# A four-network graph kernel: the first network's normalised rows are split into two f16 halves in SBUF and turned by a DMA transpose instead of by TensorE

## The chip, the cores and the metric

The kernel runs on one core of a Trainium2 chip. The metric is device time in microseconds (us) from one launch. The core has TensorE (PE, with its weight loads as PEld), VectorE (DVE), ScalarE (ACT), GpSimd (POOL) and SyncE (SP), which only issues DMAs and waits. Each engine works through its own list of instructions in order; semaphores hold them together.

## What is computed

Input are 64 graphs of 128 nodes with 256 features (x) and their adjacency matrices. Four small graph networks follow one another, each wrapped as `x = layernorm(x + network(x))`. The change touches the first network alone, which has three layers:

```python
for l in range(3):
    scores = leaky(si[:, :, None] + sj[:, None, :] + attn_b[l])   # si, sj = x @ attn_w[l] halves
    attn = softmax(where(mask, scores, -inf))
    h = layernorm(x + attn @ x, g1[l], beta1[l])
    x = layernorm(h + gelu(h @ W1[l] + b1[l]) @ W2[l] + b2[l], g2[l], beta2[l])
```

The matmuls of the feed-forward part are done in f16 with each operand split into a high and a low half (value = high + low); high x high, high x low and low x high are summed, which is nearly f32.

## The kernel before

The 64 graphs are 16 groups of 4 (`NG`, `G`), and three layers give 48 steps (`STEPS`), each a layer of one group. All of x stays in SBUF (`xs`). Nothing is planned at run time: each engine has a function `step(t, own)` that lists, by hand, its work in one step, and the pieces in it belong to different groups: in step t the feed-forward part is that of step t, the attention front (`gather`, `gathered`, `moments1`, `norm1`, `heads`) that of step t+1, the scores (`cols`, `bend`, `scores`, `exps`) that of step t+2, and the second normalisation (`residual2`, `moments2`, `norm2_end`, `gain2`) that of step t-1. Steps -1 to 5 and 34 to 47 are unrolled, steps 6 to 33 (12 to 33 on ACT and POOL) are a loop over pairs of steps. The first twelve steps also load masks and the other layers' weights; the last layer (t from 32, `LAST`) also starts the second network: `enter`, `moments3`, `root3`, `norm3` and some set-up. Behind the 48 steps come 18 `outer_step`s with networks two to four.

The names that matter here, with the lines of the profile:

- PE, per step: eight times `up` (L1004, 6 matmuls of 128x512 into one of three PSUM banks, `hid[HID[m]]`) and eight times `down` (L1017, 12 matmuls of 128x256, three places behind `up`); between them `gather` (L964, the attention sum), `spread` (L945), `heads` (L992, eight 128x128 f32 transposes of z into two PSUM banks, `agg`) and `turn` (L954).
- ACT: two GELU passes per m (L742, L744), `bend` (L705), `norm1` (L727, writes z), `heads` (L736, PSUM to the f16 high half in `ht`), `exps` (L713), `pt_copy` (L720).
- DVE: `gelu_low` (L1411), `cols` (L1342, eight products with a sum, both operands in SBUF, then L1346), `gathered` (L1386), `moments1` (L1368 to L1376), `drop` (L1398), `residual2` (L1421), `moments2` (L1433 to L1441), `scores` (L1353, L1357), `norm2_end` (L1464, four instructions in SBUF), `head_low` (L1405, the low half in `ht`).
- POOL: `root` (L476, a power -0.5), `mask_scores` (L541), `gain1` (L485 and L488, scale and shift z into `hb`), `gain2` (L495 and L498, scale and shift `z2` into `xs`), all of the gains 128x1024 f32 with two SBUF operands; `enter` (L507) in the last layer.

Three waits tie a step to the one before: `up(t, m=0)` on PE needs both halves in `ht`; `up(t, m)` needs the low GELU half of whichever m used its bank last; and `gathered(s)` on DVE, which overwrites z, needs `hb_ready` of step s-1, that is, the end of POOL's `gain1`:

```python
def gathered(s):
    wait(eng, hb_ready, s)
    wait(eng, ht_ready, KD * s)
    eng.wait_ge(rinv_ready, s + 1)
```

## Time and profile before

| | |
|---|---|
| median of 3 runs | 1756.19 us (1754.94 to 1762.08) |
| the profiled execution's own time | 1757.44 us |
| its span, first to last instruction | 1755.6 us |
| granted TensorE clock, mean | 0.979 of full speed |
| busy: PE, PEld, DVE, ACT, POOL | 1632.7, 1184.5, 1502.6, 1274.0, 929.8 us |
| share of the span | 93%, 67%, 86%, 73%, 53% |
| chain of work that ended last | PE 51%, ACT 18%, DVE 16%, issue 7%, POOL 5% |

Busy shares are means over stages. A matmul's end is modelled, and the next one starts before it, so a matmul row's duration is longer than its share of PE's time; the distance between starts is the better measure. A row of a timeline gives the start, the time, the engine, the line, the operation, what it writes and reads, and in brackets how long the engine stood idle before it and what released it. Where x4 stands, four like instructions in a row were merged.

### The profile page before, as it was taken

The page shows a single profiled execution, that of the slowest core. Times are in us where ns is not written, and L with a number is a line of the kernel's source. Part 1 is how long each engine was busy: PE and PEld are TensorE (multiplying, and loading weights), DVE is VectorE, ACT ScalarE, POOL GpSimd, SP SyncE. Part 2 cuts the span into 40 slices and gives each one's busy share as a digit, 9 for nine tenths or more (in the row PEclk, how much of TensorE's full clock was granted, in tenths as well). Part 3 has the DMA queues.
Part 4 walks back from the last instruction along what each step waited for, and adds up shares of the span by engine and source line. Part 5 has one row for each costly group of instructions (what it writes and reads, how often), then busy time and mean ns, then how long its engine had stood idle before and what let it go on. Part 6 is the DMA issues. An engine that isn't in the chain of part 4 may idle for free.

```text
span 1755.6 us, 34718 instructions
## 1 busy us (share of the span) xinstructions
PE 1632.7 (93%) x10748; PEld 1184.5 (67%) x10748; DVE 1502.6 (86%) x4607; ACT 1274.0 (73%) x2753; POOL 929.8 (53%) x650
## 2 busy tenths in 40 slices
PE   3999999999999999999998998997879999999995
PEld 2677666777776777777675666765566777777773
DVE  5788888898889888898889889899878989999873
ACT  3888887877777777877777776776646777777774
POOL 3366656654555445544565665667454445454442
PEclk8999999999999999999999999999999999999997
DMA  8301100010000000000100000000100010110001
GB/s 283 87 29 27 38 25 6 6 36 0 0 0 0 0 0 0 0 0 0 45 13 26 13 25 13 25 25 13 37 7 7 19 37 19 37 37 19 31 25 36
DMA packets 49750, 45.90 MB, mean 26 GB/s; under 512 B 2432, under 2 KB 48176, under 8 KB 49648
## 3 DMA queue, kind: packets, MB, share of 16 engines
q1 hardware_dynamic: 48384, 41.87, 7.9%
q0 software_dynamic: 400, 1.97, 0.3%
q8 instruction: 51, 0.84, 0.2%
q10 hardware_dynamic: 864, 0.81, 0.2%
q14 instruction: 51, 0.42, 0.1%
HBM read 36.25 MB, written 8.39 MB: 25 GB/s over the span
## 4 chain that ended last, share of the span: by engine, by line
PE 51%; ACT 18%; DVE 16%; issue 7%; POOL 5%; DVEq 1%; DMA 0%; ACTq 0%; POOLq 0%
PE bank L1004 18%; PE bank L1017 16%; DVE junk L1342 4%; PE bank L1078 3%; PE bank L1114 3%; ACT bank L744 3%; ACT gt L742 3%; PE bank L1068 2%; PE bank L964 2%; DVE z L1386 2%; ACT z L727 2%; DVE gt L1411 2%; POOL xin L614 2%; PE bank L992 2%; PE bank L1088 2%
## 5 line engine op out<-in xcount | busy, mean ns | idle before, releaser
L1017 PE MATMUL bank<-w2h,gt 128*128 (+1 forms) x3072 | 568.3, 273 | 0.0
L1004 PE MATMUL bank<-ht,w1h 128*128 128x512 f16 x1536 | 461.6, 382 | 41.5 <-DVE gt L1411 40.6
L742 ACT ACTIVATE gt<-bank,b1c 128x512 f16<-128x512 f32 x384 | 263.5, 686 | 239.0 <-PE bank L1004 238.2
L1017 PE MATMUL bank<-w2l,gt 128*128 (+1 forms) x1536 | 420.0, 273 | 0.0
L1017 PEld LDWEIGHTS bank<-w2h,gt 128*128 128x128 f16 x3072 | 302.2, 98 | 55.6 <-issue 0.3
L1411 DVE TENSOR_TENSOR gt<-bank,gt 128x512 f16<-128x512 f32 x384 | 259.4, 685 | 92.0 <-ACT bank L744 91.6
L476 POOL TENSOR_TENSOR rstd<-ve,half 128x4 f32<-128x4 f32 x96 | 97.8, 1019 | 394.4 <-DVE ve L1376 309.6
L1004 PE MATMUL bank<-ht,w1l 128*128 128x512 f16 x768 | 293.8, 383 | 0.0
L744 ACT ACTIVATE bank<-bank,b1c 128x512 f32<-128x512 f32 x384 | 252.8, 658 | 0.0
L1004 PEld LDWEIGHTS bank<-ht,w1h 128*128 (+1 forms) x1536 | 146.8, 98 | 154.5 <-DVE gt L1411 35.0
L1017 PEld LDWEIGHTS bank<-w2l,gt 128*128 128x128 f16 x1536 | 150.9, 98 | 43.6 <-issue 0.3
L1464 DVE TENSOR_SCALAR z<-z,mv,rstd 128x256 f32<-128x256 f32 x192 | 156.8, 876 | 2.3 <-POOL rstd L476 2.3
L1342 DVE SCALAR_TENSOR_TENSOR junk<-xs,aw 128x256 f32 (+1 forms) x384 | 142.5, 435 | 13.9 <-DMA ab<-in_L_gnn_attn_b 8.2
L495 POOL TENSOR_TENSOR xs<-z,g2b 128x1024 f32<-128x1024 f32 (+1 forms) x48 | 113.0, 2354 | 50.8 <-DVE z L1464 50.8
L1004 PEld LDWEIGHTS bank<-ht,w1l 128*128 (+1 forms) x768 | 75.7, 99 | 92.1 <-issue 2.6
L727 ACT ACTIVATE z<-z,drop,rstd 128x256 f32<-128x256 f32 x192 | 99.7, 596 | 30.1 <-DVE drop L1398 30.1
L488 POOL TENSOR_TENSOR hb<-hb,betab 128x1024 f32<-128x1024 f32 x48 | 116.9, 2436 | 5.5 <-POOL hb L485 3.3
L498 POOL TENSOR_TENSOR xs<-xs,beta2b 128x1024 f32<-128x1024 f32 (+1 forms) x48 | 113.1, 2357 | 5.7 <-POOL xs L495 3.5
L485 POOL TENSOR_TENSOR hb<-z,g1b 128x1024 f32<-128x1024 f32 x48 | 113.3, 2361 | 0.9 <-ACT z L727 0.8
L614 POOL TENSOR_TENSOR aw<-aw,w2l 128x1024 f32<-128x1024 f32 x16 | 55.9, 3491 | 75.9 <-ACT w2l L807 75.9
L964 PE MATMUL bank<-xs,pts 128*128 (+1 forms) x384 | 93.8, 388 | 0.7 <-ACT pts L720 0.7
L586 POOL TENSOR_SCALAR beta2b<-beta2b 128x4 f32<-128x4 f32 x48 | 14.1, 294 | 147.8 <-DVE beta2b L1486 147.5
(201 smaller groups left out, 3399.6 us busy)
## 6 DMA issues: line engine op xcount, KB each, us to landing
xs<-in_x SPq DMA_DIRECT2D x16, 512.0 KB, 4.6
xin<-in_x SPq DMA_DIRECT2D x16, 512.0 KB, 4.0
out<-xin SPq DMA_DIRECT2D x16, 512.0 KB, 3.2
adji<-in_adj SPq DMA_DIRECT2D x28, 256.0 KB, 3.7
xin<-in_L_gnn_W SPq DMA_DIRECT2D x8, 512.0 KB, 4.0
gt<-in_L_gnn_W SPq DMA_DIRECT2D x2, 1024.0 KB, 10.8
z<-in_adj SPq DMA_DIRECT2D x4, 256.0 KB, 10.3
aw<-in_L_gnn_attn_w ACTq DMA_DIRECT2D x1, 512.0 KB, 7.7
```

The costliest lines, as they stand in the source:

```text
L485: eng.tensor_tensor(out=hb[:, own, :, :], in0=z[:, :, :], in1=wide(g1b, l), op=ALU.mult)\
L488: eng.tensor_tensor(out=hb[:, own, :, :], in0=hb[:, own, :, :], in1=wide(betab, l), op=ALU.add)\
L498: eng.tensor_tensor(out=xs[:, slot, :, :], in0=xs[:, slot, :, :], in1=wide(beta2b, l), op=ALU.add)\
L727: ins = eng.activation(z[:, g, :], z[:, g, :], ACT.Identity, scale=rstd1[:, g:g + 1], bias=drop1[:, g:g + 1])
L742: eng.activation(gt[:, 0, m, :], hid[HID[m]][:, :], ACT.Gelu, scale=1.0 / WS, bias=b1c[:, l, m:m + 1]).then_inc(gh_done, 1)
L744: eng.activation(hid[HID[m]][:, :], hid[HID[m]][:, :], ACT.Gelu, scale=1.0 / WS, bias=b1c[:, l, m:m + 1]).then_inc(gelu_done, 1)
L964: eng.matmul(pair(agg, g), pts[:, g, :], xs[:, slot_of(s), g, :], start=True, stop=True)\
L1004: ins = eng.matmul(hid[HID[m]][:, :], w[:, l, k, m * 128:(m + 1) * 128], ht[own][:, a, k, :], start=(n == 0), stop=(n == 3 * KD - 1))
L1017: ins = eng.matmul(pair(ff, g), gt[:, a, k, g * N:(g + 1) * N], w[:, l, k, :], start=(k == 0 and a == 0 and w is w2h and g % 2 == 0), stop ...
L1342: eng.scalar_tensor_tensor(out=junk[:, a, :], in0=xs[:, slot, g, :], scalar=1.0, in1=aw[:, l, a * D:(a + 1) * D], op0=ALU.mult, op1=ALU.mu ...
L1411: eng.tensor_tensor(out=gt[:, 1, m, :], in0=hid[HID[m]][:, :], in1=gt[:, 0, m, :], op=ALU.subtract)\
L1464: ins = eng.tensor_scalar(z2[:, g, :], z2[:, g, :], mv2[:, g, 0:1], rstd2[:, g:g + 1], ALU.subtract, ALU.mult)
```

## The change

In the first network ACT now copies z, still in SBUF, as f16 into the first half of a new tile `zh`, and DVE writes the rest, z minus that half, into the second (`zl_ready`). One DMA transpose per step, issued by SP (the first two by ACT), turns the 128 x 2048 f16 tile in blocks of 128x128 into `ht`; `up(t, m=0)` waits for it (`ht_in`). PE's eight transposes, ACT's two and DVE's two PSUM reads go. `gain1` on POOL now waits for `zl_ready` and stands behind `gain2` in every step (before, only in the last layer); `norm2_end` on DVE stands behind `head_low`, ahead of `gelu_low(t, 4)`. The shift `drop1` is made by POOL in two instructions behind `root`, no longer by DVE. The ring of hidden banks `HID` is another. To make room, `junk` becomes a part of `zh`, so `cols` waits for the transpose of two steps before, and `edge` a part of `mask`.

```diff
-HID = (0, 1, 0, 2, 1, 0, 2, 1)
+HID = (0, 1, 2, 0, 1, 2, 0, 1)
...
+        zh = sb("zh", [128, 2, KD, G, 128], F16)
+        junk = zh[:, 0, :, :, :].rearrange("p k g n -> p (k g n)").bitcast(F32).rearrange("p (a d) -> p a d", a=2)
...
+            def turn_heads(s):
+
+                eng.wait_ge(zl_ready, s + 1)
+                eng.dma_start_transpose(ht[s % 2][:, :, :, :].rearrange("p a k (g n) -> p (a k g) n", n=N),
+                                        zh[:, :, :, :, :].rearrange("p a k g n -> p (a k g n)")).then_inc(ht_in, 16)
...
-            with eng.Fori(NG, STEPS) as s:
-                eng.wait_ge(x_stored, s - (NG - 1))
-                eng.sem_inc(x_ready, 1)
+            for t in range(NG - NG_FIRST, LAST + 1):
+                turn_heads(t + 1)
+                back_in_place(t)
...
+            def drop(s):
+
+                eng.tensor_scalar(minus1[:, :], mv1[:, :, 0], -1.0, None, ALU.mult).then_inc(minus1_ready, 1)
+                eng.wait_ge(minus1_ready, s + 1)
+                eng.wait_ge(rstd1_ready, s + 1)
+                eng.tensor_tensor(out=drop1[:, :], in0=minus1[:, :], in1=rstd1[:, :], op=ALU.mult)\
+                   .then_inc(drop1_ready, 1)
...
-                eng.wait_ge(z_ready, s + 1)
+                eng.wait_ge(zl_ready, s + 1)
                 wait(eng, ff_read, 2 * (s - 1))
                 eng.tensor_tensor(out=hb[:, own, :, :], in0=z[:, :, :], in1=wide(g1b, l), op=ALU.mult)\
...
                     root(var1_ready, rstd1_ready, ve1, rstd1, t + 1)
+                    drop(t + 1)
...
+                if there(t - 1):
+                    gain2(t - 1, layer(t - 1))
+                if there(t + 1):
+                    gain1(t + 1, layer(t + 1), 1 - own)
                 if ends:
-                    if there(t - 1):
-                        gain2(t - 1, layer(t - 1))
-                    if there(t + 1):
-                        gain1(t + 1, layer(t + 1), 1 - own)
                     root3(t - 2)
-                else:
-                    if there(t + 1):
-                        gain1(t + 1, layer(t + 1), 1 - own)
-                    if there(t - 1):
-                        gain2(t - 1, layer(t - 1))
...
+            def heads(s):
+
+                if there(s):
+                    eng.wait_ge(z_ready, s + 1)
+                    eng.activation(zh[:, 0, :, :, :].rearrange("p k g n -> p g k n"),
+                                   z[:, :, :].rearrange("p g (k n) -> p g k n", k=KD), ACT.Copy).then_inc(hth_done, 1)
...
                         norm1(t + 1)
+                        heads(t + 1)
                     if m == 4:
-                        heads(t + 1, 1 - own)
                         exps(t + 2)
...
-            def heads(s):
-                if there(s):
-                    eng.wait_ge(z_ready, s + 1)
-                    for k in range(KD):
-                        for g in range(G):
-                            ins = eng.transpose(agg[k][:, g * N:(g + 1) * N], z[:, g, k * 128:(k + 1) * 128],
-                                                ident[:, :])
-                        ins.then_inc(ht_ready, 1)
...
-                        eng.wait_ge(htl_done, KD * (t + 1))
+                        eng.wait_ge(ht_in, 16 * (t + 1))
...
-                    wait(eng, ht_ready, KD * s)
                     eng.wait_ge(rinv_ready, s + 1)
...
+            def head_low(s):
+                if there(s):
+                    eng.wait_ge(hth_done, s + 1)
+                    eng.tensor_tensor(out=zh[:, 1, :, :, :].rearrange("p k g n -> p g k n"),
+                                      in0=z[:, :, :].rearrange("p g (k n) -> p g k n", k=KD),
+                                      in1=zh[:, 0, :, :, :].rearrange("p k g n -> p g k n"),
+                                      op=ALU.subtract).then_inc(zl_ready, 1)
...
-                drop(t + 1)
...
                 gelu_low(t, 3)
+                if not isinstance(t, int) or t >= 0:
+                    head_low(t + 1)
+                norm2_end(t - 1)
...
-                else:
-                    norm2_end(t - 1)
-                if not isinstance(t, int) or t >= 0:
-                    head_low(t + 1, 1 - own)
```

Where the rows move, on the two engines of which the prediction speaks. POOL in one step of the middle steps, before: the two gains of the first normalisation (`hb`) stand ahead of those of the second (`xs`).

```order
L476 TENSOR_TENSOR rstd<-ve,half 128x4 [waits var1_ready]
L541 TENSOR_TENSOR v<-v,mask 128x512 [waits bent]
L476 TENSOR_TENSOR rstd<-ve,half 128x4 [waits var2_ready]
L485 TENSOR_TENSOR hb<-z,g1b 128x1024 [waits ff_read,z_ready]
L488 TENSOR_TENSOR hb<-hb,betab 128x1024 [waits hb_chain]
L495 TENSOR_TENSOR xs<-z,g2b 128x1024 [waits z2_ready]
L498 TENSOR_TENSOR xs<-xs,beta2b 128x1024 [waits x_chain]
```

POOL in the same step of the changed kernel (its own line numbers; L506 and L509 are the two that make `drop1`):

```order
L502 TENSOR_TENSOR rstd<-ve,half 128x4 [waits var1_ready]
L506 TENSOR_SCALAR minus<-mv 128x4
L509 TENSOR_TENSOR drop<-minus,rstd 128x4 [waits rstd1_ready,minus1_ready]
L575 TENSOR_TENSOR v<-v,mask 128x512 [waits bent]
L502 TENSOR_TENSOR rstd<-ve,half 128x4 [waits var2_ready]
L529 TENSOR_TENSOR xs<-z,g2b 128x1024 [waits z2_ready]
L532 TENSOR_TENSOR xs<-xs,beta2b 128x1024 [waits x_chain]
L519 TENSOR_TENSOR hb<-z,g1b 128x1024 [waits ff_read,zl_ready]
L522 TENSOR_TENSOR hb<-hb,betab 128x1024 [waits hb_chain]
```

The `hb` gains are now the last that POOL does in a step, and wait for a later event. DVE in the changed kernel, from the end of `scores` to the next step's `gathered` (L1435 is `gelu_low`, L1427 the new `head_low`, L1488 `norm2_end`, L1372 `cols`, L1415 `gathered`):

```order
L1387 TENSOR_REDUCE nm<-v 128x4 [waits score_chain]
L1435 TENSOR_TENSOR gt<-bank,gt 128x512 [waits gelu_done]
L1427 TENSOR_TENSOR zh<-z,zh 128x4x2x128 [waits hth_done]
L1488 TENSOR_SCALAR z<-z,mv,rstd 128x256 [waits rstd2_ready]
L1488 TENSOR_SCALAR z<-z,mv,rstd 128x256 x3
...
L1435 TENSOR_TENSOR gt<-bank,gt 128x512 [waits gelu_done]
L1372 SCALAR_TENSOR_TENSOR zh,sij<-xs,aw 128x256 [waits ht_in,cols_done,bent,x_ready]
L1372 SCALAR_TENSOR_TENSOR zh,sij<-xs,aw 128x256 [waits cols_done] x7
L1376 TENSOR_SCALAR si<-sij,ab 128x4 [waits cols_done]
L1392 RECIPROCAL rinv<-rs 128x4 [waits exp_done]
L1415 SCALAR_TENSOR_TENSOR z<-bank,rinv,xs 128x256 [waits agg_ready,rinv_ready,hb_ready]
```

Before, `norm2_end` came two `gelu_low` behind `scores` and `head_low` behind it; now `head_low` comes first and `norm2_end` right behind it.

## Rows read from the trace of the kernel before

**Rows 1.** Busy time by stretch (us): first twelve steps but one, middle steps, last layer.

```profile
core 0: us, PE busy (x) PEld busy (x) DVE busy (x) ACT busy (x) POOL busy (x), PEclk, DMA share, GB/s
72.20:350.40 278.20, 274.48 (x1898) 196.14 (x1897) 241.35 (x669) 231.28 (x445) 167.95 (x96) 1.00 0.08 22
350.40:893.00 542.60, 538.66 (x3698) 381.99 (x3697) 484.05 (x1344) 407.86 (x814) 281.36 (x155) 1.00 0.02 7
893.00:1231.80 338.80, 309.08 (x2049) 215.13 (x2048) 303.74 (x884) 244.08 (x492) 211.33 (x156) 0.97 0.07 20
```

**Rows 2.** Timeline of PE, one middle step: start us, us, engine, line, operation.

```profile
800.43 0.60 PE L1004 MATMUL bank<-ht,w1h 128*128 128x512 f16 x2 [0.29 <-DVE gt L1411]
...
807.38 1.04 PE L992 MATMUL bank<-ident,z 128*128 128x128 f32 x8
808.26 0.27 PE L1017 MATMUL bank<-w2h,gt 128*128 x1
...
817.82 0.59 PE L1004 MATMUL bank<-ht,w1h 128*128 128x512 f16 x2
```

**Rows 3.** Timeline of DVE, the same middle step and the start of the next.

```profile
802.41 0.15 DVE L1376 TENSOR_SCALAR ve<-mv 128x1 f32<-128x1 f32 x1
...
808.57 1.28 DVE L1411 TENSOR_TENSOR gt<-bank,gt 128x512 f16<-128x512 f32 x2
809.77 4.16 DVE L1464 TENSOR_SCALAR z<-z,mv,rstd 128x256 f32<-128x256 f32 x4
...
822.07 0.23 DVE L1346 TENSOR_SCALAR si<-sij,ab 128x4 f32<-128x4 f32 x1
...
826.97 0.15 DVE L1376 TENSOR_SCALAR ve<-mv 128x1 f32<-128x1 f32 x1
```

**Rows 4.** Timeline of POOL, the same middle step.

```profile
802.64 1.02 POOL L476 TENSOR_TENSOR rstd<-ve,half 128x4 f32<-128x4 f32 x1 [8.23 <-DVE ve L1376]
...
810.92 2.53 POOL L488 TENSOR_TENSOR hb<-hb,betab 128x1024 f32<-128x1024 f32 x1 [0.16 <-POOL hb L485]
```

**Rows 5.** Timeline of POOL in the last layer, where gain2 stands ahead of gain1.

```profile
1104.51 2.36 POOL L495 TENSOR_TENSOR xs<-z,g2b 128x1024 f32<-128x1024 f32 x1 [1.59 <-DVE z L1464]
...
1111.70 2.35 POOL L488 TENSOR_TENSOR hb<-hb,betab 128x1024 f32<-128x1024 f32 x1
...
1139.42 2.35 POOL L488 TENSOR_TENSOR hb<-hb,betab 128x1024 f32<-128x1024 f32 x1
```

**Rows 6.** Timeline of DVE in the last layer.

```profile
1103.06 1.37 DVE L1464 TENSOR_SCALAR z<-z,mv,rstd 128x256 f32<-128x256 f32 x4
...
1140.03 2.02 DVE L1342 SCALAR_TENSOR_TENSOR junk<-xs,aw 128x256 f32<-128x256 f32 x1
...
1144.51 0.45 DVE L1346 TENSOR_SCALAR si<-sij,ab 128x4 f32<-128x4 f32 x1
```

**Rows 7.** Timeline of ACT, the same middle step.

```profile
804.50 2.08 ACT L727 ACTIVATE z<-z,drop,rstd 128x256 f32<-128x256 f32 x4 [0.16 <-DVE drop L1398]
806.48 0.67 ACT L742 ACTIVATE gt<-bank,b1c 128x512 f16<-128x512 f32 x1
...
807.68 0.69 ACT L742 ACTIVATE gt<-bank,b1c 128x512 f16<-128x512 f32 x1
```

**Rows 8.** Groups of instructions: count, busy us, mean ns of one, idle before.

```profile
L688 ACT ACTIVATE w1h<-xin 128x1024 f16<-128x1024 f32 x4 | 4.2, 1057 | 0.1
L1296 DVE SCALAR_TENSOR_TENSOR w1l<-gt,g1c,w1h 128x1024 f16<-128x1024 f32 x2 | 2.5, 1276 | 0.0
L516 POOL TENSOR_SCALAR minus<-mv 128x4 f32<-128x4 f32 x16 | 4.2, 262 | 1.3
L520 POOL TENSOR_TENSOR drop<-minus,rstd 128x4 f32<-128x4 f32 x16 | 5.7, 354 | 1.3
```

**Rows 9.** DMA issues: what, queue, count, KB each, median us to landing.

```profile
out<-xin SPq DMA_DIRECT2D x16, 512.0 KB, 3.2
...
gt<-in_L_gnn_W SPq DMA_DIRECT2D x2, 1024.0 KB, 10.8
```

More of the change, by code:

```diff
@@ L137, in networks @@
         bs1, bs2 = last[:, 0:D], last[:, D:2 * D]
-        part0, part1, bpart0, bpart1 = (edge[:, i, :].bitcast(BF16) for i in range(4))
+        part0, part1, bpart0, bpart1 = (room1[:, 1472 + 128 * i:1600 + 128 * i].bitcast(BF16) for i in range(4))
         hot = mask[:, :, :, :].rearrange("p s g n -> p s (g n)")
@@ L413, in store, with back_in_place @@
                 eng.dma_start(out[s].rearrange("g n d -> n g d"), y[b][:, :, :]).then_inc(out_done[b], 16)
-            with eng.Fori(NG, STEPS) as s:
-                eng.wait_ge(x_stored, s - (NG - 1))
-                eng.sem_inc(x_ready, 1)
+            def back_in_place(t):
+                for s in range(NG if t == NG - NG_FIRST else NG + t - 2, NG + t - 1):
+                    eng.wait_ge(x_stored, s - (NG - 1))
+                    eng.sem_inc(x_ready, 1)
+            for t in range(NG - NG_FIRST, LAST + 1):
+                turn_heads(t + 1)
+                back_in_place(t)
             def load_x_again(g):
@@ L892, in step @@
                         norm1(t + 1)
+                        heads(t + 1)
                     if m == 4:
-                        heads(t + 1, 1 - own)
                         exps(t + 2)
+                        if isinstance(t, int) and t + 1 < ACT_TURNS:
+                            turn_heads(t + 1, 1 - own)
                     if m == 6:
@@ L961, in gather @@
                     eng.wait_ge(x_ready, s + 1)
-                    wait(eng, htl_done, KD * s)
+                    wait(eng, ln1_chain, (2 * G + 2) * (s - 1) + G)
                     for g in range(G):
@@ L985, in late_shift @@
                 ins.then_inc(shift_ready, 1)
-            def heads(s):
-                if there(s):
-                    eng.wait_ge(z_ready, s + 1)
-                    for k in range(KD):
-                        for g in range(G):
-                            ins = eng.transpose(agg[k][:, g * N:(g + 1) * N], z[:, g, k * 128:(k + 1) * 128],
-                                                ident[:, :])
-                        ins.then_inc(ht_ready, 1)
             def up(t, l, own, m):
@@ L1338, in cols @@
                     wait(eng, bent, s)
+                    wait(eng, ht_in, 16 * (s - 1))
                     for g in range(G):
@@ L1391, in moments1 @@
                 if there(s):
+                    wait(eng, drop1_ready, s)
                     moments(z, st1, mv1, ve1, ln1_chain, (2 * G + 2) * s, var1_ready)
-            def drop(s):
+            def head_low(s):
                 if there(s):
-                    eng.wait_ge(rstd1_ready, s + 1)
-                    eng.scalar_tensor_tensor(out=drop1[:, :], in0=mv1[:, :, 0], scalar=-1.0, in1=rstd1[:, :],
-                                             op0=ALU.mult, op1=ALU.mult).then_inc(drop1_ready, 1)
-            def head_low(s, own):
-                if there(s):
-                    for k in range(KD):
-                        eng.wait_ge(hth_done, KD * s + k + 1)
-                        eng.tensor_tensor(out=ht[own][:, 1, k, :], in0=agg[k][:, :], in1=ht[own][:, 0, k, :],
-                                          op=ALU.subtract).then_inc(htl_done, 1)
+                    eng.wait_ge(hth_done, s + 1)
[3 more added lines that the diff above has]
+                                      op=ALU.subtract).then_inc(zl_ready, 1)
             def gelu_low(t, m):
@@ L1505, in hots, with outer_cols @@
                     ins.then_inc(hot_ready, 1)
-            def outer_cols(s, graphs=range(G)):
+            def outer_cols(s, graphs=range(G), scrap=junk):
                 if inside(s):
@@ L1674, in step @@
                     shift(0, 0, ff[0])
-                    head_low(0, 0)
+                    head_low(0)
                 gelu_low(t, 2)
@@ L1683, in step @@
                         first_mask(g)
-                if ends:
-                    norm2_end(t - 1)
                 gelu_low(t, 3)
+                if not isinstance(t, int) or t >= 0:
+                    head_low(t + 1)
+                norm2_end(t - 1)
                 if fronts:
@@ L1693, in step @@
                     moments3(t - 2)
-                else:
-                    norm2_end(t - 1)
-                if not isinstance(t, int) or t >= 0:
-                    head_low(t + 1, 1 - own)
                 gelu_low(t, 5)
```

45 lines of the change are left out of this document (29 added, 16 removed).

## The prediction

> **What bounds the kernel now.** I read the busy times by stretch first, then one step on each engine, then the last layer, because it already has a part of the new order.
>
> [rows 1] cut the span at starts of `gather`. Each step issues 168 matmuls, so the 3698 of the second line are 22 steps (t = 12 to 33): 542.6 us, or 24.66 us a step, with PE busy 538.7 us of them. The first line holds 11 steps (t = 1 to 11) in 278.2 us, the third 12 intervals of the last layer in 338.8 us, where PE is idle for 30 us. So TensorE's own list sets the pace over most of the 48 steps, at the upper level of its clock (granted 1.00, 2.4 GHz, in the first two stretches and 0.97 in the third). The eighteen outer steps behind them are not touched.
>
> Within a step [rows 2] PE stands still once, 0.29 us ahead of an `up` that waits for a low GELU half. The eight transposes of z take from 807.38 to 808.26, 0.88 us. A reader who stops here sees a gain of 0.88 us a step.
>
> But other lists are nearly as full: DVE is busy 484.1 of 542.6 us [rows 1]. And DVE and POOL hinder each other. The four instructions of `norm2_end` take 4.16 us in a middle step, from 809.77 [rows 3]; in the last layer, with POOL waiting, the same four take 1.37 us [rows 6]. In the middle step `gain1` runs beside them; its second instruction ends at 810.92 + 2.53 = 813.45 [rows 4], and `norm2_end` ends at 813.93. In the last layer a single `cols` instruction takes 2.02 us from 1140.03 [rows 6], and ends just behind POOL's `gain1`, at 1139.42 + 2.35 = 1141.77 [rows 5]; eight of them, the first's wait aside, then take up to 1144.51, 2.74 us. So a DVE instruction with its operands in SBUF waits out a whole POOL gain. An instruction of DVE that reads PSUM, as `gelu_low` does, is not on that list.
>
> **What the change does, part by part.** PE loses the 0.88 us. ACT trades two PSUM copies for one of 128x1024 to f16 in SBUF; the nearest row has just that form, 1.06 us [rows 8]. DVE trades two subtractions for one of 128x1024; nearest is L1296, 1.28 us, f16 out of f32 with two SBUF operands [rows 8]. `drop1` costs POOL 0.26 + 0.35 us [rows 8] behind `root`, where it had been one tiny DVE instruction; DVE gets about 0.1 us back. `norm2_end` no longer meets `gain1`, so its 4.16 us become 1.37 us. That looks like a gift of 2.8 us to DVE, but on DVE that time was cover: PE waited for none of it.
>
> The price is where the gains go. Up to now `gain1` ran early in the step, with half a step to spare before the next `gathered`. Now its order is head_low, `norm2_end`, `gain2`, `gain1`, and POOL's list has nothing between. So both ends of it lie on a circle: `cols` of the next step, which DVE can't pass, waits out `gain1`; behind `cols` come `gathered` and `moments1`; behind them `root`, `drop1`, `norm1`, ACT's copy, `head_low`, `norm2_end`, and the gains again. A step cannot be shorter than this circle. Its parts:
>
> - `gain2` and `gain1`, back to back: from 1104.51 to 1111.70 + 2.35 = 1114.05 [rows 5], 9.54 us.
> - What is left of `cols` behind the last gain, and up to L1346: 2.74 us for eight, 2.40 us if one slips in between the two instructions of `gain1`, as one of `norm2_end` does in the middle step.
> - From L1346 to the end of the first variance: 822.07 to 826.97 + 0.15 [rows 3], 5.05 us.
> - From that variance (802.41 + 0.15 = 802.56) to `gelu_low(t, 3)`: 6.01 us as it stands (808.57) [rows 3], 5.9 us without `drop`. ACT's side of the same way: `root` ends at 802.64 + 1.02 = 803.66 [rows 4], the two new POOL instructions and hand-offs bring 804.6, `norm1` 2.08, the copy 1.06, GELU of m = 3 1.20 (806.48 to 807.68) [rows 7]: 809.0, so 6.4 us.
> - `gelu_low` 0.64 (half of 1.28), `head_low` 1.28, `norm2_end` 1.37, and 0.08 us to POOL (1103.06 + 1.37 to 1104.51): 3.37 us.
>
> The sum is 9.54 + 2.40 + 5.05 + 5.9 + 3.37 = 26.3 us at least and 9.54 + 2.74 + 5.05 + 6.4 + 3.37 = 27.1 us at most. I take 26.7 us: ACT's side, since the longer one counts, and one `cols` that slips in (26.76 us). Against 24.66 us that is 2.04 us more in every middle step, although PE has 0.88 us less to do; PE will wait instead, at the first `down` of a step (for `residual2`) and at `up` of m = 0 (for a low GELU half).
>
> The other two stretches: 11 first steps at 26.7 us are 293.7 us, 15.5 us over 278.2; the masks and late halves that POOL has there fit into the 5 us of `gathered` and `moments1`. In the last layer the circle exists already (`gain2` ahead of `gain1`, `cols` waiting at their tail), so it gets longer only by what is put into it: `head_low` 1.28 us, less what DVE's `drop` costs it now. I take 1.2 us for 12 intervals, 14 us, with 0 and 2 us as ends.
>
> **The transpose itself** has no row. Its time is bounded by the 3.2 us in which a 512 KB tile lands that leaves SBUF, and by 10.8 us for 1 MB [rows 9]. It is nearest to the first, since it moves 512 KB in one issue: some 4 us. It may start when `head_low` ends; `up` of m = 0 comes 9.25 us behind the start of `gelu_low(t, 3)` in the old order (808.57 to 817.82) [rows 2, 3], less 0.64 and 1.28 for what comes first, so some 7 us are free, and some 2.5 us more where PE waits on the circle anyway. At 4 us it is hidden and costs nothing; nothing else is due on SP's queue in the middle steps. At 10.8 us it would cost 10.8 - 9.5 = 1.3 us a step. The Trainium skill, "VectorE: DVE Perf Modes", section "The three transpose paths", speaks against this part: it puts one 128x128 block at 390 ns on TensorE and 1309 ns on the DMA crossbar and advises TensorE where PSUM will do. This trace has a block on TensorE at 0.11 us (0.88 by eight); no row here shows the crossbar. Sixteen blocks at the page's figure, one behind the other, would be an estimated 20.9 us.
>
> **Sum.** 22 x 2.04 = 44.9, with 15.5 and 14: 74 us on the profiled execution's 1757.44 us, 1832 us. That execution lies 1.25 us above the median of the three runs, which is nothing here. With 26.3 and 27.1 us, and 0 and 2 us in the last layer, the case runs from 36 + 11 + 0 = 47 to 54 + 20 + 24 = 98 us, so 1804 to 1856 us.
>
> **The rivals.**
> - *PE stays the bound* (faster). `cols` gets through ahead of `gain1`, or waits only for the tail of one gain, as in the step of [rows 6]. Then a step loses 0.88 us; the 0.29 us wait is not won, since the new `HID` has a reuse at distance two at m = 0 where the old one had it at m = 2. 48 x 0.88 = 42 us less: 1715 us. For it: PE is busy 99% of the middle steps. Against it: it needs the gains to end some 3 us earlier than the rows above let them.
> - *Both about cancel*: the circle is there but 1.5 us shorter than its rows sum up to, and 25.2 us in the middle steps are balanced by the last layer: 1757 us, no change.
> - *The transpose is too long.* From some 9.5 us on, `up` of m = 0 waits for it in every step. At 10.8 us that is 1832 + 46 x 1.3, about 1892 us. The page's block time would do this much more strongly: 20.9 us are 13.9 us beyond the 7 free ones, less PE's 0.88 us, in 46 steps, an estimated 2356 us.
>
> **Chances.** The circle 0.68, PE the bound 0.19, no change 0.05, a transpose too long 0.08. The predicted time is that of the first. A range that leaves out the last case must reach down to the faster one: 1712 to 1862 us; the likeliest case's own range is 1804 to 1856 us. A measurement of this kernel tells 0.5% from no change, so: faster 0.19, same 0.05, slower 0.76.
>
> **What would show it.** Right: middle steps of 26 to 27 us; PE idle some 3 us in each; two `cols` of a step over 0.6 us, one of them over 2 us, beside L522; `norm2_end` at 0.4 us each; transposes that land before PE asks. Wrong: `cols` at 0.42 us throughout, `up` of m = 0 waiting for a DMA, or steps of 24 us.

## The result and the profile after

The changed kernel takes 1833.06 us (median of 4 runs, 1830.4 to 1834.46), the kernel before in the same comparison 1756.75 us: a ratio of 1.0427, 95% interval 1.0411 to 1.0444. The prediction was 1832 us. The total came out, and so did the circle of waits behind it; three of the smaller terms did not, and their errors happened to cancel.

Busy time by stretch in the changed kernel, cut at starts of `gather` as in [rows 1] (first eleven steps, 22 middle steps, last layer, then what lies ahead of them and behind them; columns as there):

```profile
77.20:376.30 299.10, 269.60 (x1809) 183.98 (x1810) 234.02 (x652) 230.75 (x434) 170.34 (x117) 1.00 0.17 39
376.30:965.20 588.90, 531.59 (x3521) 362.58 (x3520) 474.91 (x1299) 406.24 (x792) 286.61 (x200) 0.99 0.12 26
965.20:1307.50 342.30, 295.20 (x1953) 201.97 (x1952) 318.84 (x861) 243.69 (x480) 220.20 (x181) 0.98 0.17 38
0.00:77.20 77.20, 37.52 (x202) 26.01 (x202) 40.99 (x112) 36.14 (x75) 24.14 (x28) 0.82 0.75 220
1307.50:1828.20 520.70, 469.24 (x2883) 361.87 (x2881) 429.12 (x1590) 354.51 (x925) 247.22 (x222) 0.97 0.09 27
```

The middle steps take 588.9 / 22 = 26.77 us where they took 24.66. PE is now busy for 531.6 of 588.9 us, before for 538.7 of 542.6: it has less to do and waits. No engine is full any more, so something that runs through several of them sets the pace.

One middle step on PE. The same instruction, `up` of m = 0, opens two steps 26.73 us apart; between them the first `down` waits for `residual2`:

```profile
829.94 0.60 PE L1035 MATMUL bank<-ht,w1h 128*128 128x512 f16 x2 [0.95 <-DVE gt L1435]
...
843.40 0.27 PE L1048 MATMUL bank<-w2h,gt 128*128 x1 [2.02 <-DVE z L1445]
...
856.67 0.60 PE L1035 MATMUL bank<-ht,w1h 128*128 128x512 f16 x2 [0.94 <-DVE gt L1435]
```

The same step on POOL, from the last instruction of one `gain1` to that of the next:

```profile
832.10 2.36 POOL L522 TENSOR_TENSOR hb<-hb,betab 128x1024 f32<-128x1024 f32 x1 [0.17 <-POOL hb L519]
842.11 1.02 POOL L502 TENSOR_TENSOR rstd<-ve,half 128x4 f32<-128x4 f32 x1 [7.65 <-DVE ve L1406]
...
843.42 0.20 POOL L509 TENSOR_TENSOR drop<-minus,rstd 128x4 f32<-128x4 f32 x1
...
851.47 2.35 POOL L529 TENSOR_TENSOR xs<-z,g2b 128x1024 f32 x1 [3.63 <-DVE z L1488]
...
858.81 2.35 POOL L522 TENSOR_TENSOR hb<-hb,betab 128x1024 f32<-128x1024 f32 x1 [0.17 <-POOL hb L519]
```

And on DVE, with `norm1` and the copy on ACT after it:

```profile
831.40 0.82 DVE L1372 SCALAR_TENSOR_TENSOR zh<-xs,aw 128x256 f32 x1
832.15 2.59 DVE L1372 SCALAR_TENSOR_TENSOR zh<-xs,aw 128x256 f32 x1
...
836.97 0.23 DVE L1376 TENSOR_SCALAR si<-sij,ab 128x4 f32<-128x4 f32 x1
...
841.88 0.15 DVE L1406 TENSOR_SCALAR ve<-mv 128x1 f32<-128x1 f32 x1
...
847.98 0.69 DVE L1435 TENSOR_TENSOR gt<-bank,gt 128x512 f16<-128x512 f32 x1
848.59 1.22 DVE L1427 TENSOR_TENSOR zh<-z,zh 128x1024 f16<-128x1024 f32 x1
849.72 1.38 DVE L1488 TENSOR_SCALAR z<-z,mv,rstd 128x256 f32<-128x256 f32 x4
```

```profile
843.66 2.08 ACT L757 ACTIVATE z<-z,drop,rstd 128x256 f32<-128x256 f32 x4 [2.89 <-POOL drop L509]
845.76 1.06 ACT L765 ACTIVATE zh<-z 128x1024 f16<-128x1024 f32 x1
```

Read them as one loop. `cols` (L1372) starts at 831.40, is let through once in the gap between POOL's two instructions (0.82 us), and is then held for 2.59 us, until 834.74; POOL's L522 ends at 832.10 + 2.36 = 834.46. From there on every part of the circle can be read off and set beside its forecast:

| part of the circle | forecast | here |
|---|---|---|
| rest of `cols` after the last gain, up to L1376 | 2.40 | 834.46 to 836.97: 2.51 |
| to the end of the first variance | 5.05 | 836.97 to 842.03: 5.06 |
| root, drop, `norm1`, copy, GELU, to `gelu_low(t, 3)` | 6.4 | 842.03 to 847.98: 5.95 |
| `gelu_low`, `head_low`, `norm2_end`, hand-off to POOL | 3.37 | 847.98 to 851.47: 3.49 |
| `gain2` and `gain1` | 9.54 | 851.47 to 861.16: 9.69 |
| sum | 26.76 | 26.70 |

The transpose is a row of the DMA issues (name, queue, count, median us to landing):

```profile
ht<-zh SPq DMA_TRANSPOSE x46, 4.3
```

It lands in 4.3 us, and among the waits of the middle steps there is none of PE for a DMA. The Trainium skill, "VectorE: DVE Perf Modes", section "The three transpose paths", has 1309 ns for one 128x128 block on this path, which for sixteen in a row made an estimated 20.9 us. The measurement decides: sixteen blocks in one issue take 4.3 us, 0.27 us a block.

### The profile page after: what moved, and what is told of

Same layout as the page of the kernel before. It is cut to its first block and busy times, and to the rows that moved or that the text cites. A ratio compares the mean times of both kernels' runs of the same rounds, so it can differ in the third digit from the quotient of the medians.

```text
span 1828.2 us, 33833 instructions
## 1 busy us (share of the span) xinstructions
PE 1603.1 (88%) x10364; PEld 1136.4 (62%) x10364; DVE 1497.9 (82%) x4511; ACT 1271.3 (70%) x2705; POOL 948.5 (52%) x746
## 5 line engine op out<-in xcount | busy, mean ns | idle before, releaser
L1435 DVE TENSOR_TENSOR gt<-bank,gt 128x512 f16<-128x512 f32 x384 | 263.1, 686 | 177.8 <-ACT bank L782 177.6
L1372 DVE SCALAR_TENSOR_TENSOR zh<-xs,aw 128x256 f32 (+1 forms) x384 | 232.6, 666 | 16.6 <-DMA ab<-in_L_gnn_attn_b 8.2
L1048 PEld LDWEIGHTS bank<-w2l,gt 128*128 128x128 f16 x1536 | 150.7, 98 | 44.9 <-issue 0.8
L522 POOL TENSOR_TENSOR hb<-hb,betab 128x1024 f32<-128x1024 f32 x48 | 115.4, 2404 | 5.5 <-POOL hb L519 3.4
L1415 DVE SCALAR_TENSOR_TENSOR z<-bank,rinv,xs 128x256 f32<-128x256 f32 x192 | 79.8, 477 | 15.7 <-DVE rinv L1392 8.8
```

Source lines behind the costliest of these rows:

```text
L522: eng.tensor_tensor(out=hb[:, own, :, :], in0=hb[:, own, :, :], in1=wide(betab, l), op=ALU.add)\
L1048: ins = eng.matmul(pair(ff, g), gt[:, a, k, g * N:(g + 1) * N], w[:, l, k, :], start=(k == 0 and a == 0 and w is w2h and g % 2 == 0), stop ...
L1372: eng.scalar_tensor_tensor(out=junk[:, a, :], in0=xs[:, slot, g, :], scalar=1.0, in1=aw[:, l, a * D:(a + 1) * D], op0=ALU.mult, op1=ALU.mu ...
L1435: eng.tensor_tensor(out=gt[:, 1, m, :], in0=hid[HID[m]][:, :], in1=gt[:, 0, m, :], op=ALU.subtract)\
```

## The experiments

Two questions were open: whether the circle is closed by the way a running gain holds `cols`, or only by the wait of `gathered` for `gain1`'s result; and whether the transpose, the new ring, TensorE or POOL's order carries the price. Lengths in the table are distances between starts of `gather`, in us; "middle" is one of 22 steps.

| kernel | first 11 steps | middle | last layer | median | ratio to before, 95% interval |
|---|---|---|---|---|---|
| before | 278.2 | 24.66 | 338.8 | 1756.75 | 1 |
| after | 299.1 | 26.77 | 342.3 | 1833.06 | 1.0427 (1.0411 to 1.0444) |
| e1_gain1_first | 322.4 | 26.20 | 342.7 | 1838.7 | 1.0471 (1.0448 to 1.0495) |
| e2_cols_from_psum | 277.1 | 24.21 | 326.5 | 1740.33 | 0.9906 (0.9881 to 0.9931) |
| e3_gain1_early | 294.4 | 25.55 | 339.1 | 1797.16 | 1.0242 (1.0217 to 1.0268) |
| e4_no_beta2 | 280.0 | 25.03 | 321.6 | 1751.03 | 0.9964 (0.9951 to 0.9977) |
| e5_turn_twice | 308.4 | 27.30 | 350.9 | 1860.57 | 1.0589 (1.0571 to 1.0606) |
| e6_pe_transposes_back | 298.1 | 26.85 | 342.7 | 1834.35 | 1.0440 (1.0422 to 1.0457) |
| e7_before_gain2_first | 292.1 | 27.15 | 339.8 | 1827.42 | 1.0410 (1.0380 to 1.0440) |
| e8_root_later | 277.9 | 24.72 | 320.1 | 1744.45 | 0.9931 (0.9915 to 0.9948) |
| e9_before_root_later | 283.3 | 25.73 | 322.0 | 1763.4 | 1.0032 (1.0020 to 1.0043) |
| e10_gelu3_first | 279.4 | 24.72 | 322.2 | 1746.0 | 0.9937 (0.9920 to 0.9953) |
| e11_gelu3_first_pe | 279.6 | 24.72 | 322.5 | 1747.3 | 0.9940 (0.9923 to 0.9958) |
| e12_gelu3_old_ring | 279.2 | 24.73 | 324.2 | 1747.89 | 0.9948 (0.9931 to 0.9966) |

### e1: only POOL's order turned back

```diff
-                if there(t - 1):
-                    gain2(t - 1, layer(t - 1))
-                if there(t + 1):
+                if there(t + 1) and not ends:
                     gain1(t + 1, layer(t + 1), 1 - own)
+                if there(t - 1):
+                    gain2(t - 1, layer(t - 1))
+                if there(t + 1) and ends:
+                    gain1(t + 1, layer(t + 1), 1 - own)
```

> The changed kernel with only GpSimd's order in the first 34 steps turned round: gain1 ahead of gain2 again, still behind head_low. hb_ready, for which the next gathered waits, comes one gain pair (4.7 us) sooner; the last gain ends when it ended before. Theory 1 (a step is as long as the circle, because cols, which stands ahead of gathered, waits out whichever gain is running): nothing is won, 26.7 to 27.1 us a step, 1830 to 1850 us. Rival A (the price is only that gathered waits for gain1's result): 4.7 us leave the circle, TensorE is the bound at some 24 us a step, 33 steps x 2.7 = 89 us less, about 1745 us.

Measured: 1838.7 us. A middle step on POOL and DVE:

```profile
707.85 2.51 POOL L522 TENSOR_TENSOR hb<-hb,betab 128x1024 f32<-128x1024 f32 x1 [0.17 <-POOL hb L519]
...
712.85 2.36 POOL L532 TENSOR_TENSOR xs<-xs,beta2b  x1 [0.18 <-POOL xs L529]
```

```profile
713.30 2.18 DVE L1374 SCALAR_TENSOR_TENSOR zh<-xs,aw 128x256 f32 x1
...
718.78 1.66 DVE L1417 SCALAR_TENSOR_TENSOR z<-bank,rinv,xs 128x256 f32<-128x256 f32 x4 [0.41 <-DVE rinv L1394]
```

`hb` is complete at 710.36, and `gathered` (L1417) starts 8.4 us later. Meanwhile `cols` is held until 713.30 + 2.18 = 715.48 by a gain whose result neither of them needs. So the wait for `gain1` is not the price, and rival A falls. The middle step is 0.57 us shorter. The first steps are longer by 23 us: there `norm2_end` starts just ahead of `gain1`, which now comes first, and is held beside it. Its four instructions, 1.38 us where no gain runs, take

```profile
156.22 5.52 DVE L1490 TENSOR_SCALAR z<-z,mv,rstd 128x256 f32<-128x256 f32 x4
```

Three low GELU halves, for which PE waits, start only behind them. PE's granted clock over these eleven steps is 0.92, in the changed kernel 1.00, and PE is busy for 287.4 us with the work that took 269.6 us there; how the 23 us divide between the hold and the clock was not tried.

### e2: cols with one operand in PSUM

```diff
+                    wait(eng, pt_copied, s)
...
-                                                     in1=aw[:, l, a * D:(a + 1) * D], op0=ALU.mult, op1=ALU.mult,
+                                                     in1=(sp[:, 0:D] if not isinstance(s, int) or s > 1 else aw[:, l, a * D:(a + 1) * D]), op0=ALU.mult, op1=ALU.mult,
```

> The changed kernel with cols multiplying x by 256 columns of the PSUM bank sp instead of the attention weights in SBUF (from step 2 on; the scores are other numbers, so the output is not the reference's). Everything else, the wait of gathered for hb_ready included, stays. Theory 1 (a DVE instruction with two SBUF operands is held by a running gain): every cols takes about 0.42 us, gets through beside the gains, the 2.4 us behind the last gain leave the circle, 24.0 to 24.6 us a step, 46 steps x 2.2 to 2.7 = 101 to 124 us less: 1710 to 1732 us. Rival A (gathered's wait for gain1 is the whole price, cols only fills that wait): no change, 1828 to 1838 us.

Measured: 1740.33 us, 93 us less than the changed kernel; the forecast had 101 to 124. The middle step is 24.21 us, inside its forecast; the first steps go from 27.2 to 25.2 us. POOL and DVE side by side:

```profile
714.88 2.35 POOL L519 TENSOR_TENSOR hb<-z,g1b 128x1024 f32<-128x1024 f32 x1
717.39 2.36 POOL L522 TENSOR_TENSOR hb<-hb,betab 128x1024 f32<-128x1024 f32 x1 [0.17 <-POOL hb L519]
```

```profile
716.62 0.41 DVE L1373 SCALAR_TENSOR_TENSOR zh<-xs,bank 128x256 f32<-128x256 f32 x1
...
719.00 0.42 DVE L1373 SCALAR_TENSOR_TENSOR zh<-xs,bank 128x256 f32<-128x256 f32 x1
```

All eight `cols` run from 716.62 to 719.42, in the middle of `gain1`, at 0.41 to 0.42 us each. The order, the transpose and the ring are those of the changed kernel; one wait was added (`pt_copied`, for the bank that `cols` now reads), and the scores are other numbers. So the hold of `cols` by a running gain is the link that makes the circle too long. The Trainium skill, "SBUF — State Buffer", section "SBUF: two separate sides", states the rule: VectorE and GpSimd share one port pair, which a VectorE instruction with two SBUF inputs (or in a two-port mode) and a GpSimd instruction that reads SBUF lock against each other for their whole length. The trace agrees: held 2.59 us with two SBUF operands, not held with one.

### e4: a shorter gain

```diff
-                eng.tensor_tensor(out=xs[:, slot, :, :], in0=xs[:, slot, :, :], in1=wide(beta2b, l), op=ALU.add)\
+                eng.tensor_tensor(out=xs[:, slot, :, 0:1], in0=xs[:, slot, :, 0:1],
+                                  in1=wide(beta2b, l)[:, :, 0:1], op=ALU.add)\
```

> The changed kernel with the second instruction of gain2 cut to one feature of 256 (the shift of the second normalisation is left out for the others). Theory 1: some 2.05 us leave the circle in every step, 24.7 us a step or TensorE's 24, 46 x 2.05 = 94 us less: 1730 to 1745 us. Rival C (GpSimd's work lies beside the path, TensorE or the transposes set the step): 1828 to 1838 us.

Measured: 1751.03 us, 82 us less, and 26.77 - 25.03 = 1.74 us a step. Rival C falls: GpSimd's work lies on the path. Of the 2.05 us, 0.3 us are not won, and the total lies above the forecast of 1730 to 1745 us. With the short instruction no `cols` slips in between two gains any more:

```profile
706.48 2.35 POOL L522 TENSOR_TENSOR hb<-hb,betab 128x1024 f32<-128x1024 f32 x1 [0.17 <-POOL hb L519]
```

```profile
711.69 0.23 DVE L1377 TENSOR_SCALAR si<-sij,ab 128x4 f32<-128x4 f32 x1
```

From the end of the last gain (708.83) to L1377 it is 2.86 us, in the changed kernel 2.51.

### e3: gain1 early again

```diff
-                eng.wait_ge(zl_ready, s + 1)
+                eng.wait_ge(gate, s + 1)
...
+                if there(t + 1) and not ends:
+                    gain1(t + 1, layer(t + 1), 1 - own, z_ready)
                 if there(t - 1):
                     root(var2_ready, rstd2_ready, ve2, rstd2, t - 1)
                 if there(t - 1):
                     gain2(t - 1, layer(t - 1))
-                if there(t + 1):
-                    gain1(t + 1, layer(t + 1), 1 - own)
+                if there(t + 1) and ends:
+                    gain1(t + 1, layer(t + 1), 1 - own, zl_ready)
```

> The changed kernel with gain1 waiting for the normalised z itself, as in the kernel before, and ahead of the second root, in the first 34 steps; in the last layer as it is. Theory 1: only gain2 is left behind norm2_end. In the step read, z is ready at 845.7, so gain1 would run to 850.5; head_low would wait for it from 848.6 to 850.5, norm2_end would end at 853.2 and gain2 at 858.0, where the gains now end at 861.2: 3.2 us shorter than 26.7, so TensorE or what is next sets 24.0 to 24.7 us a step, 33 x 2.0 to 2.7 = 66 to 89 us less, 1744 to 1767 us. Rival B (the late part is the transpose, head_low and what leads to up): head_low is 1.9 us later in every step, so 33 x 1.9 = 63 us more, up to 1896 us.

Measured: 1797.16 us, between the two forecasts. The step is 25.55 us and not 24.0 to 24.7. The DVE rows show what the forecast had left out:

```profile
716.74 2.13 DVE L1464 TENSOR_SCALAR ve<-mv 128x3 f32<-128x3 f32 x1
...
720.97 1.47 DVE L1429 TENSOR_TENSOR zh<-z,zh 128x1024 f16<-128x1024 f32 x1
723.37 1.38 DVE L1490 TENSOR_SCALAR z<-z,mv,rstd 128x256 f32<-128x256 f32 x4 [0.92 <-POOL rstd L502]
724.67 1.28 DVE L1437 TENSOR_TENSOR gt<-bank,gt 128x512 f16<-128x512 f32 x2
```

The early `gain1` (716.50 to 721.37) holds even a TENSOR_SCALAR of 3 columns for 2.13 us (0.17 us where nothing runs beside it), and holds `head_low` at its end, at 721.37 (1.47 us instead of 1.22). The second root, for which `norm2_end` waits 0.92 us, stands behind this `gain1` in POOL's list and starts at 721.32. Everything behind is late: the low GELU halves of m = 4 and 5 start at 724.67 only, and PE waits 1.52 us for one. A gain that is moved does not stop holding; it holds something else.

### e7: POOL's order alone, in the kernel before

```diff
                 if ends:
-                    if there(t - 1):
-                        gain2(t - 1, layer(t - 1))
-                    if there(t + 1):
-                        gain1(t + 1, layer(t + 1), 1 - own)
                     root3(t - 2)
-                else:
-                    if there(t + 1):
-                        gain1(t + 1, layer(t + 1), 1 - own)
-                    if there(t - 1):
-                        gain2(t - 1, layer(t - 1))
```

with `gain2`, then `gain1` ahead of `if ends:` in every step.

> The kernel before, with one part of the change: GpSimd's gain2 ahead of gain1 in every step (transposes on TensorE, norm2_end and the wait of gain1 for z as before). Theory 1: in the step of before norm2_end, no longer held by gain1, ends at 811.1, the gains run from 811.2 to 820.7, and cols, which had been through by 821, gets through at 823.1, so a step grows by 1.0 to 1.6 us: 33 x 1.0 to 1.6 = 33 to 53 us over 1757, 1790 to 1810 us. Rival B (the price comes from the transpose and its new waits, not from the gains): no change, 1752 to 1762 us.

Measured: 1827.42 us, more than forecast: the expectation added the delay of one step to an undisturbed step, and did not close the circle. Middle steps, busy time:

```profile
363.50:960.80 597.30, 547.85 (x3697) 385.22 (x3696) 471.48 (x1343) 407.03 (x814) 277.56 (x155) 0.99 0.02 6
```

27.15 us a step with no DMA transpose, no copy in SBUF and no new ring. In the kernel before, this one swap costs 71 us; the whole change costs 76. Swapped back in the changed kernel (e1) it wins nothing, because there `gain1` waits for `head_low`, so that both pairs of gains run late in either order.

### e5 and e6: the transpose, and TensorE's share

e5 makes each transpose of SP twice, one behind the other:

```diff
+                eng.dma_start_transpose(...).then_inc(ht_once, 16)
+                eng.wait_ge(ht_once, 16 * (s - ACT_TURNS + 1))
                 eng.dma_start_transpose(...).then_inc(ht_in, 16)
```

> The changed kernel with every DMA transpose that SP issues made twice, the second when the first has landed, and TensorE's up waiting for the second. Theory 1 (the transpose is hidden): in the step read the low half is ready at 849.8 and up of m = 0 starts at 856.7, so 4.3 + 4.3 us and the hand-offs end some 2 us late, but TensorE stands still 3 us a step on the circle anyway and gathered needs its gather only at 863: 1830 to 1845 us. Rival B (the time of the transpose is on the path): 45 x 4.3 = 194 us more, about 2027 us.

Measured: 1860.57 us, 27 us more, outside both forecasts. Now PE does wait for the DMA:

```profile
738.80 0.60 PE L1039 MATMUL bank<-ht,w1h 128*128 128x512 f16 x2 [2.08 <-DMA ht<-zh]
```

A step grows by 0.53 us, not by 4.3: about 3.8 us of a longer transpose are free (PE's granted clock in the middle steps is 0.95, in the changed kernel 0.99; its part in the 0.53 us was not separated). What the forecast missed is that `cols` waits for the same landing, since its scrap tile `junk` lies in `zh`: 19 times between 400 and 900 us, 13.4 us in all. Rival B falls for the transpose as it is.

e6 puts the eight transposes of z back into PE's list at m = 4:

```diff
+                    if m == 4 and there(t + 1):
+                        eng.wait_ge(z_ready, t + 2)
+                        for k in range(KD):
+                            for g in range(G):
+                                eng.transpose(agg[k][:, g * N:(g + 1) * N], z[:, g, k * 128:(k + 1) * 128], ident[:, :])
```

> The changed kernel with the eight transposes of z put back on TensorE where they stood (their result is not used). Theory 1 (TensorE waits for the circle, so its 0.88 us a step were never won): no change, 1828 to 1838 us. Rival C (TensorE's own list still sets the step): 46 x 0.88 = 40 us more, about 1873 us.

Measured: 1834.35 us, which is no change. PE's 0.88 us a step were taken off an engine that then waited for longer than that.

### e8: the second root taken out of the circle

`norm2_end` had to wait for POOL's root, `gain2` for `norm2_end`. If DVE multiplies by g2 and POOL by the root, `norm2_end` needs nothing from POOL and can stand behind `moments2`:

```diff
-                    eng.wait_ge(rstd2_ready, t + 1)
+                    eng.wait_ge(ln2_chain, (G + 2) * t + G + 2)
                     for g in range(G):
-                        ins = eng.tensor_scalar(z2[:, g, :], z2[:, g, :], mv2[:, g, 0:1], rstd2[:, g:g + 1],
-                                                ALU.subtract, ALU.mult)
+                        ins = eng.scalar_tensor_tensor(out=z2[:, g, :], in0=z2[:, g, :], scalar=mv2[:, g, 0:1],
+                                                       in1=g2b[:, layer(t), :],
+                                                       op0=ALU.subtract, op1=ALU.mult)
...
-                eng.tensor_tensor(out=xs[:, slot, :, :], in0=z2[:, :, :], in1=wide(g2b, l), op=ALU.mult)\
+                eng.wait_ge(rstd2_ready, s + 1)
+                eng.tensor_tensor(out=xs[:, slot, :, :], in0=z2[:, :, :],
+                                  in1=rstd2[:, :].unsqueeze(2).to_broadcast([128, G, D]), op=ALU.mult)\
...
                 moments2(t - 1)
+                norm2_end(t - 1)
                 scores(t + 2)
```

> The changed kernel with the two factors of the second normalisation exchanged: VectorE takes the mean away and multiplies by g2, right behind moments2 and without waiting for the second root; GpSimd's gain2 multiplies by the root and adds the shift. Theory 1: in the step read z2 is ready near 848.3, gain2 runs to 853.1 and gain1 to 857.9, where the gains now end at 861.2. 3.3 us leave the circle, TensorE or what is next sets 24.0 to 24.7 us a step, and with 46 steps x 2.1 to 2.7 less: 1709 to 1736 us. Rival B (scores and exps come 1.6 us later and gain2 now holds head_low, so the transpose and the GELUs are late instead): no better than 1797 us, the time of gain1_early.

Measured: 1744.45 us, 89 us under the changed kernel and 0.7% under the kernel before, outside both forecasts. The stretches:

```profile
76.90:354.80 277.90, 266.97 (x1808) 185.37 (x1809) 216.23 (x652) 230.74 (x434) 176.95 (x118) 1.00 0.18 42
354.80:898.60 543.80, 526.39 (x3521) 358.72 (x3520) 444.65 (x1299) 405.55 (x792) 292.32 (x200) 1.00 0.13 28
898.60:1218.70 320.10, 293.83 (x1954) 202.78 (x1953) 298.70 (x861) 243.18 (x480) 223.35 (x180) 0.99 0.18 41
```

Against before it wins 18.7 us in the last layer and gives 76.9 - 72.2 = 4.7 us back at the start; the middle steps stand at 24.72 us, about where they were. DVE and POOL in one step:

```profile
700.76 0.85 DVE L1374 SCALAR_TENSOR_TENSOR zh<-xs,aw 128x256 f32 x1
...
714.17 1.71 DVE L1490 SCALAR_TENSOR_TENSOR z<-z,mv,g2b 128x256 f32<-128x256 f32 x4
...
725.54 0.96 DVE L1374 SCALAR_TENSOR_TENSOR zh<-xs,aw 128x256 f32 x1
```

```profile
716.20 1.89 POOL L530 TENSOR_TENSOR xs<-z,rstd 128x1024 f32 x1 [0.94 <-DVE z L1490]
718.32 3.06 POOL L534 TENSOR_TENSOR xs<-xs,beta2b  x1 [0.23 <-POOL xs L530]
...
723.87 2.35 POOL L522 TENSOR_TENSOR hb<-hb,betab 128x1024 f32<-128x1024 f32 x1 [0.17 <-POOL hb L519]
```

The circle is shorter, but it is still closed. `gain1` ends at 723.87 + 2.35 = 726.22, and the first `cols`, held by it, 0.28 us later, at 726.50, as in the changed kernel (834.46 and 834.74); so it is in all 22 middle steps. From the end of one first `cols` (701.61) DVE's list runs on to the end of `norm2_end` (715.88), and the gains, from 716.20, to the end of the next (726.50): 24.89 us in this step. It lost about 2 us and not the 3.3 of the forecast: no `cols` slips in between the gains, `norm2_end` takes 1.71 us with its new operand instead of 1.38, and `head_low`, now beside `gain2`, makes L534 take 3.06 us instead of 2.35, which the shorter L530 wins back only in part.

A second circle is nearly as long. It runs over ACT:

```profile
711.05 2.08 ACT L759 ACTIVATE z<-z,drop,rstd 128x256 f32<-128x256 f32 x4 [0.96 <-POOL drop L509]
...
724.11 0.69 ACT L784 ACTIVATE bank<-bank,b1c 128x512 f32<-128x512 f32 x1
```

Between `drop` and the last GELU pass, at 724.80, ACT is never idle; `gelu_low` and the next `cols`, at 725.54, follow at once on DVE; from `cols` through `gathered`, `moments1` and the root to the end of `drop` it is 711.01 - 700.76 = 10.25 us. Together that is 24.78 us, but with the 0.43 us that the gain holds the first `cols` (0.85 us instead of 0.42). In e2, where no `cols` is held, the same way closes at 24.21 us a step. So in e8 the circle of gains sets the pace, by half a microsecond; that is read from rows, no run shortened it further. In this step nothing on either circle waits for TensorE.

### e9 to e12: is there more to win?

> The kernel before, transposes on TensorE, with the exchange of root_later alone (VectorE multiplies by g2 right behind moments2, GpSimd by the root). Theory 1: its middle steps are bound by TensorE at 24.66 us and can win the 0.29 us wait at most; the last layer, where the circle of gains existed already, wins what root_later won there against it, 10 to 19 us: 1735 to 1750 us, level with root_later's 1744 us, so the transposes by DMA bring nothing there. Rival E (the transposes by DMA are what makes root_later faster than before): no gain, 1752 to 1762 us.

e9 has e8's edits in the kernel before, with that kernel's order on POOL:

```diff
                 moments2(t - 1)
+                norm2_end(t - 1)
                 scores(t + 2)
...
-                if ends:
-                    norm2_end(t - 1)
...
-                else:
-                    norm2_end(t - 1)
```

Measured: 1763.4 us, slower than before. The last layer wins nearly what it won in e8 (322.0 us, there 320.1), but in the middle steps the moved `norm2_end` now meets `gain1` and is held (one of its four instructions takes 2.57 us): 25.73 us a step. Both theories named a time, and neither was right.

e10 puts `gelu_low(t, 3)` ahead of `scores` in e8:

```diff
                 norm2_end(t - 1)
+                gelu_low(t, 3)
                 scores(t + 2)
...
-                gelu_low(t, 3)
                 if not isinstance(t, int) or t >= 0:
                     head_low(t + 1)
```

> root_later with gelu_low(t, 3) ahead of scores. In root_later's middle step TensorE waits 0.43 us for the low half of m = 3 and 0.31 us for that of m = 6, and 24.72 - 0.74 = 23.98 us is its own work. Theory 1: the 0.43 us go, 24.3 us a step, 46 x 0.43 = 20 us less: 1722 to 1734 us. Rival F (VectorE and ScalarE form the next circle, cols to gathered to norm1 to exps to the last GELU to cols, and scores behind gelu_low makes exps later): no gain, 1740 to 1750 us.

> gelu3_first with the eight transposes of z put back on TensorE (result not used), as in pe_transposes_back. Theory 1 (now that the circle of gains is out of the way TensorE's list is what counts): 46 x 0.5 to 0.88 = 23 to 40 us more than gelu3_first, where the same load on the changed kernel cost 1 us. Rival F (another circle sets the step): less than 10 us more.

> gelu3_first with the ring of hidden banks of the kernel before. Theory 1: up of m = 0 then reuses the bank of m = 5, not of m = 6, and up of m = 2 that of m = 0, so the 0.31 us wait for m = 6 moves to the early part of the step, where the low half of m = 0 waits behind gathered: within 10 us of gelu3_first, rather slower. Rival F: no change within 3 us.

e11 is e10 with the diff of e6, and e12 is e10 with

```diff
-HID = (0, 1, 2, 0, 1, 2, 0, 1)
+HID = (0, 1, 0, 2, 1, 0, 2, 1)
```

Measured: 1746.0, 1747.3 and 1747.89 us, and 24.72 us, 24.72 us and 24.73 us a step. Theory 1 falls on e10 and e11; the times are those of rival F, and e12 lies within both forecasts. But F's circle over ScalarE is not the one that holds the step. As in e8, the first `cols` waits out `gain1` in every middle step; in e10:

```profile
702.00 2.35 POOL L522 TENSOR_TENSOR hb<-hb,betab 128x1024 f32<-128x1024 f32 x1 [0.17 <-POOL hb L519]
```

```profile
703.80 0.83 DVE L1374 SCALAR_TENSOR_TENSOR zh<-xs,aw 128x256 f32 x1
```

The gain ends at 704.35, the `cols` at 704.63, again 0.28 us later. Neither `gelu_low(t, 3)` nor the ring nor PE's transposes stand on this circle. The clearest is e11, whose middle steps read

```profile
357.90:901.70 543.80, 541.20 (x3697) 380.54 (x3696) 444.21 (x1299) 405.95 (x792) 292.47 (x200) 1.00 0.13 28
```

PE is busy for 541.2 us of 543.8, in e10 for 522.4 of 543.8. So a PE that is 99% busy, as in [rows 1], does not by itself show that PE sets the pace: here a circle of nearly the same length does, and a list of PE that is 18.8 / 22 = 0.85 us shorter wins nothing. Whether PE's list was the bound in the kernel before, no run shows. e8 stays the fastest of the kernels that compute the whole result.

## Why the prediction came out, step by step

- **The circle** of gains, held `cols` and the first normalisation: shown by its own rows (26.70 us against 26.76), by e2 (open one link, 93 us gone) and e4 (shorten one link, 82 us gone). That the sum comes within 0.06 us is partly luck: four of its parts were 0.39 us too short together, ACT's 0.45 us too long. 22 middle steps cost 588.9 - 542.6 = 46.3 us; forecast 44.9.
- **Its marks** are all there: steps of 26.7 us, PE idle for 0.95 + 2.02 us of one, two `cols` of the step over 0.6 us and one of these over 2 (so in 14 of the 22 steps, in the others only the long one), the four `norm2_end` at 1.38 us together, no PE wait for the transpose.
- **ACT's side** of it was put at 6.4 us and was taken because it was the longer one. The way took 5.95 us, which is near the 5.9 us that the prediction had for DVE's own list: ACT is through at 847.29 + 0.65 = 847.94, and `gelu_low` follows at 847.98 without DVE having been idle. `norm1`, the copy and GELU were right; the mis-sized term is POOL's two instructions and their hand-offs, from the end of the root (843.13) to `norm1` (843.66) 0.53 us where 0.94 had been put.

```profile
847.29 0.65 ACT L782 ACTIVATE bank<-bank,b1c 128x512 f32<-128x512 f32 x1
```

- **The transpose** was taken as 4 us and hidden; it takes 4.3 us and is hidden (e5: with about 3.8 us to spare). The prediction had the room end at `up`, at some 9.5 us; `cols`, which waits for the same landing, was not in its reckoning and ends it sooner.
- **The first steps** were mis-sized: 20.9 us, forecast 15.5. The prediction let masks and late weight halves fit into POOL's free 5 us. POOL has the room, but ACT does not: its mask pieces wait for POOL's mask, which waits for the held `cols`, and with the weight half they push `norm1` back. ACT in one such step:

```profile
220.50 0.63 ACT L724 ACTIVATE adji<-adji 128x512 bf16<-128x512 int32 x1 [5.47 <-POOL mask L566]
...
227.11 2.09 ACT L757 ACTIVATE z<-z,drop,rstd 128x256 f32<-128x256 f32 x4
```

  `drop` is there at 225.58 + 0.20 = 225.78, `norm1` starts 1.3 us later without having waited for it. Seven of the steps take 27.5 to 27.9 us.
- **The last layer** was mis-sized the other way: 3.5 us, forecast 14. The 1.2 us for `head_low` were added to all 12 intervals. Seven of them did grow, by 0.0 to 2.4 us (7.2 us in all), but the three long ones with set-up work of the second network (30.6, 30.4 and 32.7 us before) each got about 2 us shorter; the last two together grew by 2.4. So the step that failed is the path: the circle does not set every interval of the last layer. Why those three shrank was not tried.
- **The start** had no term and costs 77.2 - 72.2 = 5.0 us: the first transpose has nothing to hide behind and lands while the loads run. PE's row for it, and the landings of the two transposes in the first 80 us:

```profile
51.16 1.01 PE L1035 MATMUL bank<-ht,w1h 128*128 128x512 f16 x2 [6.27 <-DMA ht<-zh]
```

```profile
DMA to landing us min/median/max: 4.3/6.6/8.9
```

- **Sum** of the trace: 20.9 + 46.3 + 3.5 + 5.0 and -3.1 behind the last `gather` make 72.6 us, the difference of the two spans; forecast 74. The terms that came out too low, by 5.4, 5.0 and 1.4 us, and those too high, by 10.5 and 3.1, cancel but for 1.8 us: that the total came so near to 1832 us is, beyond the middle steps, luck.
- Of the rivals, "PE stays the bound" had its premise wrong: `cols` does not get through. Where it does, in e2 (which computes other scores), the middle step is 24.21 us, 0.45 us under the 24.66 of before; so of the 0.88 us that this rival would have won, about half is there to be won.

## What to carry to other kernels

When a change reorders an engine's list, write down the closed loop of waits through all engines and add it up; an engine that is 99% busy may sit beside a loop of the same length, and shortening it alone wins nothing. On VectorE and GpSimd count as waits also the holds of one by the other: a moved GpSimd instruction can hold what stands beside its new place, so put it beside work that reads PSUM (e2), or shorten the loop by giving each engine the factor that it has at hand (e8). And when a change wins less than forecast, look whether the old loop is still closed before naming a new one.
